# One decoder layer on eight cores: 128-row start products, other filler products, and three pieces of work moved

### What is the reference?

```python
h = E[token_ids] @ P.T                                    # 16 x 128 tokens, 128 -> 512
h = h + attn(layernorm(h), w_in, w_out)
h = h + ffn(layernorm(h), gate, up, down)                 # 512 -> 4096 -> 512, 4-bit weights

def attn(x, w_in, w_out):                                 # 16 heads of 32
    q, k, v, a, g = split(x @ w_in.T, 5)
    q = q * rsqrt(mean(q * q) + eps); k = tanh(k); a = clip(sigmoid(a + 2), 0.6, 0.9995)
    # in chunks of 64 tokens:
    prefix = cumprod(a)
    states = prefix * (state + cumsum(k * v / max(prefix, 1e-6)))
    y = sigmoid(g) * (q * states) + (1 - sigmoid(g)) * v
    return y @ w_out.T

def ffn(x, gate, up, down):                               # weights: NVFP4 code * scale per 32
    return (gelu(x @ dequant(gate).T) * (x @ dequant(up).T)) @ dequant(down).T
```

### What was edited?

- The products that spread the iota and the table's last row over the partitions take all 128 rows of their operands, not one. `last_row` becomes a 128x128 tile that GpSimd fills with zeros before its first row is loaded; the identity is made by comparing 128 times the iota with the product.
- Filler products of zeros: 2 with 512 columns ahead of the iota's product (4 before), 4 behind it (1 before), and 2 new ones with 128 columns behind the last row's product.
- `make_gram` stands ahead of `fold(0)`.
- `open_sum(0)` (the residual) stands ahead of the two halves of the last piece.
- On VectorE `second_stats(1)`, `second_variance(1)` stand ahead of `scale_low(0, 1)`, and `second_norm(1)` ahead of `magnitudes(1)`.

```diff
-WARM_FIRST, WARM_SECOND = 4, 1
+WARM_FIRST, WARM_SECOND, WARM_SHORT = 2, 4, 2
...
-        last_row = sb("last_row", [1, P], F32)
+        last_row = sb("last_row", [P, P], F32)
...
+            nc.gpsimd.memset(last_row[:, :], 0.0).then_inc(last_zero, 1)
             nc.gpsimd.memset(gmax[:, :], 0.0).then_inc(pool_zero, 1)
...
-            act.dma_start(last_row[:, :], table[VOCAB - 1:VOCAB, :]).then_inc(last_in, 16)
+            act.wait_ge(last_zero, 1)
+            act.dma_start(last_row[0:1, :], table[VOCAB - 1:VOCAB, :]).then_inc(last_in, 16)
...
+            def keep_warm_shortly(n):
+                for _ in range(n):
+                    nc.tensor.matmul(ps[:, WARM_BANK, 0:P], zeros[:, 0:P], zeros[:, 0:P], start=True, stop=True)
+
             def spread_last_row():
                 pe.wait_ge(last_in, 16)
-                nc.tensor.matmul(ps[:, LAST_BANK, 0:P], ones[0:1, :], last_row[:, :], start=True, stop=True)\
+                nc.tensor.matmul(ps[:, LAST_BANK, 0:P], ones[:, :], last_row[:, :], start=True, stop=True)\
                     .then_inc(last_spread, 1)
...
-            nc.tensor.matmul(ps[:, IOTA_BANK, 0:P], iota[0:1, :], ones[0:1, :], start=True, stop=True)\
+            nc.tensor.matmul(ps[:, IOTA_BANK, 0:P], iota[:, :], ones[:, :], start=True, stop=True)\
                 .then_inc(iota_turned, 1)
             keep_warm(WARM_SECOND)
             spread_last_row()
+            keep_warm_shortly(WARM_SHORT)
             make_mean()
             turn_p()
+            make_gram()
             fold(0)
-            make_gram()
             fold(1)
...
             make_piece(8)
+            open_sum(0)
             make_last_piece(0)
             make_last_piece(1)
-            open_sum(0)
             project(0, 0)
...
-                V_.tensor_tensor(ident[:, :], iota[:, :], ps[:, IOTA_BANK, 0:P], ALU.is_equal)\
+                V_.scalar_tensor_tensor(ident[:, :], iota[:, :], float(P), ps[:, IOTA_BANK, 0:P], ALU.mult,
+                                        ALU.is_equal)\
                     .then_inc(ident_ready, 1)
...
             x2_low(0)
             shift_low(1)
-            scale_low(0, 1)
             second_stats(1)
             second_variance(1)
+            scale_low(0, 1)
+            second_norm(1)
             magnitudes(1)
-            second_norm(1)
             join_signs(1)
```

More of the change, by code:

```diff
@@ L172, in lm_layer @@
         ps = ctx.enter_context(nc.psum_tensor("ps", [P, 8, W], F32))
-        ids_in, last_in, p_in, scales_in, w_out_in = (
-            sem("ids_in"), sem("last_in"), sem("p_in"), sem("scales_in"), sem("w_out_in"))
+        last_zero, ids_in, last_in, p_in, scales_in, w_out_in = (
+            sem("last_zero"), sem("ids_in"), sem("last_in"), sem("p_in"), sem("scales_in"), sem("w_out_in"))
         emb_in = [sem(f"emb_in{t}") for t in range(TT)]
```

### What did one profiled run look like?

How to read it: one execution, slowest core, us unless ns; L and a number is a source line. 1 busy time by engine, 2 the same in 40 slices (tenths; PEclk the granted TensorE clock), 3 DMA queues, 4 the chain that set the end, 5 groups by cost and what they waited for, 6 DMA issues and landing times.

```text
span 180.8 us, 3168 instructions; the slowest of 8 cores (179.3 to 180.8 us)
## 1 busy us (share of the span) xinstructions
PE 173.2 (96%) x1339; PEld 138.1 (76%) x1339; DVE 135.1 (75%) x186; ACT 86.4 (48%) x105; POOL 7.7 (4%) x18
## 2 busy tenths in 40 slices
PE   7999999978979999999999999999999999999994
PEld 2687588863469987887878778787877878788762
DVE  3605979999999999999999979598597952702113
ACT  3023697378137837729719515745552573111200
POOL 0410000200000101001001001000100000000000
PEclk9999999999999999999999999999999999999999
DMA  7899999395002613804605402600700000000003
GB/s 126 269 290 287 311 341 319 85 198 108 0 4 87 145 33 91 174 0 126 138 13 153 99 0 53 125 0 2 160 17 0 0 4 0 0 4 0 0 0 116
DMA packets 4831, 17.53 MB, mean 97 GB/s; under 512 B 690, under 2 KB 977, under 8 KB 4690
## 3 DMA queue, kind: packets, MB, share of 16 engines
q1 hardware_dynamic: 3456, 11.01, 20.1%
q0 software_dynamic: 1216, 6.32, 16.8%
q10 hardware_dynamic: 146, 0.00, 0.0%
HBM read 10.62 MB, written 0.52 MB: 62 GB/s over the span
## 4 chain that ended last, share of the span: by engine, by line
PE 76%; DVE 13%; ACT 3%; DMA 3%; issue 2%; SPq 0%; DVEq 0%
PE ps L605 45%; PE ps L638 23%; PE ps L523 5%; DMA early<-w_in 3%; DVE region L865 1%; DVE w L751 1%; DVE w L756 1%; DVE parts_sb L780 1%; PE ps L531 1%; ACT w L304 1%; DVE late L912 1%; DVE region L860 1%; DVE region L871 1%; DVE stats L900 1%; DVE region L855 1%
## 5 line engine op out<-in xcount | busy, mean ns | idle before, releaser
L605 PE MATMUL ps<-x2T,w 128*128 128x256 f16 (+1 forms) x480 | 43.3, 251 | 0.0
L605 PE MATMUL ps<-x2T,early 128*128 128x256 f16 x384 | 43.2, 273 | 0.0
L605 PEld LDWEIGHTS ps<-x2T,w 128*128 128x128 f16 x480 | 39.0, 98 | 3.8 <-issue 0.6
L605 PEld LDWEIGHTS ps<-x2T,early 128*128 128x128 f16 x384 | 37.6, 98 | 4.3
L924 DVE SCALAR_TENSOR_TENSOR region<-region,undo,ps 128x512 f32<-128x512 f32 x16 | 11.9, 746 | 23.3 <-PE ps L605 23.1
L383 ACT ACTIVATE region<-region 128x512 f16<-128x512 f32 x16 | 10.1, 631 | 35.0 <-DVE region L924 35.0
L304 ACT ACTIVATE w<-codes 128x2048 f16<-128x2048 fp8e4 x12 | 22.7, 1898 | 0.4 <-DVE codes L736 0.4
L304 ACT ACTIVATE early<-codes 128x2048 f16<-128x2048 fp8e4 x12 | 22.7, 1895 | 0.0
L638 PE MATMUL ps<-w,region 128*128 128x256 f16 (+1 forms) x144 | 22.1, 308 | 0.0
L638 PE MATMUL ps<-early,region 128*128 128x256 f16 (+1 forms) x144 | 21.8, 308 | 0.0
L376 ACT ACTIVATE region<-ps,undo 128x512 f32<-128x512 f32 x16 | 10.9, 682 | 21.5 <-PE ps L605 21.5
(11 more groups left out here) (118 smaller groups left out, 124.9 us busy)
## 6 DMA issues: line engine op xcount, KB each, us to landing
scl<-parts_sb POOLq DMA_DIRECT2D x8, 768.0 KB, 5.7
early<-w_in SPq DMA_DIRECT2D x10, 512.0 KB, 9.5
packed_sb<-packed SPq DMA_DIRECT2D x8, 384.0 KB, 3.8
w_out_sb<-w_out SPq DMA_DIRECT2D x1, 1024.0 KB, 16.8
late<-all_scales SPq DMA_DIRECT2D x1, 768.0 KB, 8.9
early<-p_rows SPq DMA_DIRECT2D x1, 256.0 KB, 3.3
out<-late SPq DMA_DIRECT2D x1, 256.0 KB, 2.1
out<-late SPq DMA_DIRECT2D x2, 128.0 KB, 1.9
```

Source lines behind the costliest of these rows:

```text
L605: last = nc.tensor.matmul(ps[:, GATE_BANK + 2 * b + m, i * TOK + first:i * TOK + first + count], w[:, ws, m, 1 - kt // 2, at:at + P], x2T[ ...
```

### What were the times without the change?

| | before |
|---|---|
| median of 3 runs | 182.64 us (182.32 to 182.88) |
| the profiled execution's own time | 182.57 us |
| its span, slowest core (core 0) | 180.8 us (cores 179.3 to 180.8) |
| TensorE busy | 173.2 us, 96% |
| VectorE busy | 135.1 us, 75% |
| ScalarE busy | 86.4 us, 48% |
| chain that ended last, by engine | PE 76%, DVE 13%, ACT 3%, DMA 3%, issue 2% |
| granted TensorE clock | 1.0 on core 0, 0.999 to 1.0 on the others |

### Faster or slower?

Run time went up by 12.9%.

| | before | after |
|---|---|---|
| median of 4 runs | 182.49 us (182.32 to 182.88) | 205.91 us (205.6 to 207.28) |
| ratio, 95% interval | | 1.1295 (1.124 to 1.1349) |
| span of the profiled execution, slowest core | 180.8 us | 204.2 us (cores 203.0 to 204.2) |
| TensorE busy | 173.2 us, 96% | 198.0 us, 97% |
| VectorE busy | 135.1 us, 75% | 135.7 us, 66% |

The change made the kernel 12.95% slower, where 1.3% faster had been forecast. Executions of one and the same kernel fall into two groups here, near 183 us and above 200 us, by whether the granted clock of some of the cores was held down, and the change is in how often that happens.

The account below looks back on a forecast made before the run. TensorE was taken to set the pace in the first 16 us and to be busy from the second tile's norm to the end. Gains of 1.5 + 0.8 = 2.3 us gave 180.3 us, range 179.2 to 181.7.

Parts of the forecast that it names:

- the dense start would bring the full rate ahead of the first fold: Kernel start: 128-row products and fillers let the first fold last 1.8 us, 1.9 us less than before.
- a faster rate can only help: First 16 us, paced by TensorE: the earlier full rate was counted only as time saved, part of a 1.5 us gain.
- The sum: Whole kernel: 1.5 us from the start plus 0.8 us from the second tile's norm, 2.3 us saved.
- The chance given to a slower result: Start: fillers and the zeroed tile delay last row, gathers and later transfers, rate no sooner; 183.4 us, slower given 0.04.
- the embeddings would be turned 2.2 us sooner: End of the first 16 us: faster first fold and no w_in wait turn the embeddings about 2.2 us sooner.
- the wait of 0.34 us: Core 0 before the first fold: its wait for w_in, 0.34 us, is filled by the Gram matrix and goes.
- the first place of the change: First 16 us, up to the turning of the embeddings: 2.2 us sooner times 0.7 surviving, 1.5 us gained.
- the norm's move is worth 0.8 us: Second tile's norm: TensorE waited 1.20 us for the normed tile, which should come about 0.8 us sooner.
- The rule that TensorE's gain is kept: From the second tile's norm on: TensorE is busy to the end, so the 0.8 us is kept.
- the residual's move saves nothing: Residual, moved ahead of the last piece: no saving, since VectorE sets the pace there.

### Why was the prediction wrong?

**The main cause.** The denser start (128-row products for the iota and the table's last row, and the fillers placed between them) brought pairs of cores to a granted TensorE clock of 0.81 from about 11 us on, which is between its two usual levels, and it stayed there until 170 to 175 us. In the four measured runs of the whole change this met every core in every run: mean clock 0.85, 205.91 us against 182.49 us. With the start alone changed, measured later beside the kernel before on one chip, 7 of 8 executions had at least one such pair and the median was 206.36 us, against none of 11 executions and 183.12 us of the kernel before. With everything changed but the start it was 1 of 10, where the kernel before had 2 of 25. One held pair is enough, since the metric is the slowest core: an execution with only cores 6 and 7 held took 206.36 us while the other six cores ended at 178.8 to 182.5 us.

**That the dense start would bring the full rate ahead of the first fold: right.** The first fold took 1.89 us instead of 3.75, beside a forecast of 1.8. With these fillers it takes the 128-row products: with one-row products and the same fillers the Gram matrix, first of the real work, still ran at half the rate (1.86 to 2.08 us) on all eight cores, against 1.16 us on most cores of the change. With 11 fillers of 512 columns ahead of one-row products it took 1.16 us on seven of eight cores too.

**That a faster rate can only help: the step that failed.** The sum counted 1.5 us gained for the start; the span grew by 23.4 us. It took the full rate as free, and the granted clock of 1.0 in the profile before as a property of the kernel. The chance given to a slower result rested on a late last row and late gathers, which stayed where they were (on core 4 the first gather was issued at 6.52 us against 6.50); a lower granted clock behind the first folds was not among the outcomes. The trace before showed that all eight cores ran the feed-forward layer densely at 1.0, and I took from that, without saying it, that no load of this kernel would lower the clock.

The Trainium skill, "TensorE: Matmul & The Clock Gate", section "Seeing it yourself", describes a peak-current limit: the clock of the whole die goes to 13/16 (0.8125) once three cores of a die run dense products, and is held while the load lasts. The level agrees with the 0.81 of these traces. Three things differ, and there the measurement decides. The kernel before runs eight cores densely for over 100 us at 1.0. Cores were held in pairs, not by die (cores 6 and 7 alone in one execution). And the level ended at 170 to 175 us while TensorE was fully busy on both sides of that moment. The load of the whole core did fall about then, as VectorE had little left to unpack and scale: on core 4 it was busy 68% of the time from 100 to 165 us and 25% from 174 to 200 us, ScalarE 42% and 15%. In both kernels in which the end was traced it came at this point of the work, so whether it is the load or the time since the fall that ends the level is not shown.

**What the lower clock costs: 23.4 us of span.** From 100 to 170 us TensorE finished 492 products instead of 593, at the same busy share of 100%. Ahead of the feed-forward layer, where VectorE sets much of the pace, only 4.3 us were lost; behind that point 19.1 us.

**That the embeddings would be turned 2.2 us sooner: too large.** They came 1.2 us sooner on the slowest core and 0.9 us on core 1. On the slowest core the Gram matrix and the first fold ended 2.5 us sooner, but TensorE then waited 0.71 us for the next piece of w_in, where the forecast had the wait of 0.34 us gone, and the next two folds took 0.64 us longer at the lower clock. Under the start alone, a core that kept its clock turned them at 13.04 us. Of the lead little arrives: with the start alone, the cores at full clock had a median span of 179.1 us against 180.1 us of the kernel before, 1.0 us where 1.5 was forecast for the first place of the change, the start and the Gram matrix together. Part of the rest went into new waits of TensorE for the scaled embeddings (0.53 to 1.39 us), and on two cores of that execution into a spell at half clock after such a wait, which put them at 181.5 and 181.6 us. Such a core sets the time: the two executions of the start alone in which no pair was held took 183.34 and 184.66 us, no less than the medians of 183.12 and 183.0 us of the kernel before beside them. So even without a held clock the start alone showed no gain in the metric.

**That the norm's move is worth 0.8 us: the wait shrank by that, the time did not.** With all but the start changed, TensorE's wait for the normed tile went from 1.20 to 0.36 us, but a new wait of 0.61 us for the tile's low part came 4.4 us later, since that part is made behind the same VectorE work as before. The rule that TensorE's gain is kept because it is busy from there on was applied to the first product only, not to the next operand it needs. The ratio of that kernel to the one before was 0.9963 (0.9929 to 0.9997), its executions with a held pair left out.

**That the residual's move saves nothing: not tried alone.** With it, the norm's move and the Gram matrix's move in, the change without its start gained 0.4%.

**What the change would bring without held clocks.** On a chip that held none of its ten executions the whole change took 183.47 us against 184.08 us, ratio 0.9955 (0.9923 to 0.9988): 0.4% faster, not 1.3%. Both kernels had shorter spells at 0.81 there, so a time with no limit at all was not measured for the whole change.

**What stays open.** What in the dense start trips the limit is not settled. That it is the full rate coming 2 to 4 us sooner is argued, not shown; in its first form, that eight cores at the full rate before 7 us always bring the held clock, the theory fell on the chip with none of ten held. On that chip ran the three kernels that would have told the early rate from the 128-row products themselves, and from the real operands of the first folds; they can't tell it there. What the other chips show is that the 128-row products have gone with both: with them and the old fillers 5 of 9 executions had a held pair, without them and with the new fillers 1 of 8, a difference that chance alone would bring about once in 11. Whether the moved Gram matrix adds to what the start does is open too: all 16 pairs were held with the whole change and 15 of 32 with the start alone, but the two were not measured side by side on one chip. Why chips differ isn't known either.

### What carries over to other kernels?

On all cores at once, a faster TensorE start is a change of load and not only of time: read the granted clock of every core after it, over several executions and more than one chip, before its gain is counted. Here the 2 us that the slow products cost at the start are small beside 23 us for a clock that is held down. And where work is pulled ahead for TensorE, follow it to the second operand it needs, not only to the first.

### What did the runs show of the hardware that was not expected?

- A granted clock of 0.81 that begins between 11 and 12 us and ends between 170 and 175 us, with TensorE fully busy on both sides of its end. In the change and in the change's start alone it lasted about 160 us.
- It goes by pairs of cores: 0.853 on cores 4 to 7 and 0.999 to 1.000 on cores 0 and 1 in one execution, 0.854 on cores 6 and 7 alone in another.
- On another chip the same level came in spells of 6 to 15 us between 13 and 44 us. The kernel before had mean clocks of 0.98 to 0.99 there in nearly all pairs, and a median of 184.08 us instead of 182.5 to 183.1.
- One-row products don't bring the full rate on as 128-row ones do: with the two spreading products at one row each, TensorE busy without a gap of note from 1.19 us to the Gram matrix at 7.12 us, that matrix took 1.86 to 2.08 us; with 128 rows it began near 6.5 us and took 1.16 on most cores.
- The early half rate doesn't show in the granted clock: on core 0 of the kernel before it reads 1.00 from 5 to 11 us, while the products of the first fold take 469 ns against 226 later. With the start alone changed, on a core that had waited between 16 and 19 us, it does: it reads 0.50 from 19 to 22 us.
